# A transformer block (attention beside a mixture of experts): ScalarE normalises batches 2 to 7, turned beside the first scores; GpSimd makes the low parts of query and key of batches 3 to 7

## The chip, the cores and the metric

The kernel runs on one core of one Trainium2 chip. Its engines work side by side, each through its own list of instructions in order: TensorE (PE in the profile), VectorE (DVE), ScalarE (ACT), GpSimd (POOL), and SyncE (SP), which here only issues DMAs. Semaphores order them. The metric is the device time of one execution in microseconds (us); lower is better.

## The reference

x has 8 batches of 512 positions with 128 values. The output is the sum of x, a causal attention with 16 heads of 8, and a mixture of 8 experts with the two best taken for each token. Both branches read the same layer norm.

```python
xn = _layernorm(x)
# attention
qkv = xn @ qkv_w.T + qkv_b                     # 16 heads of 8
q, k = apply_rope(q, cos, sin), apply_rope(k, cos, sin)
scores = q @ k.T / sqrt(8), masked above the diagonal
a = softmax(scores) @ v @ out_w.T + out_b
# experts
gate_scores = softmax(xn @ gate_w); the best 2 of 8, weights made to sum to 1
h = gelu(xn @ w1[e] + b1[e]);  y[e] = h @ w2[e] + b2[e]
out = x + a + sum over the two chosen e of weight * y[e]
```

## The kernel before

All orders are written out by hand: every engine has a function whose steps stand in the order in which it runs them.

**Periods.** The attention is cut into 32 groups: 8 batches times 4 groups of 4 heads. A group's work in one go is a period, and batch n has the periods 4n to 4n + 3 (`step(b)` with i from 0 to 3). In a period TensorE goes through 6 pairs of heads and key chunks. For each pair it computes the scores of this period's group turned (into `st`, for ScalarE's exponentials, line 767) and the scores of the group two periods later (into `wk`, for VectorE's row maxima, lines 908 to 919). The maxima of a group are turned, split in two (`mrow`), and carried by SyncE through DRAM into rows of the `stack` tiles (`put_mrows`): SyncE stores them (line 447), waits until they have landed, and loads them (line 454). TensorE waits for that load ahead of a period's first pair (`mrows`, line 1242).

**Query and key.** Those of batch n + 2 are made in batch n's periods. At i = 0 (query) and i = 1 (key) TensorE projects and ScalarE evacuates two halves (line 685), and GpSimd applies the rotation in three instructions (`rope_qk`, lines 587 to 590). At i = 2 and 3 ScalarE writes the high part (`split_high`, line 736) and VectorE the low part, the difference (`split_low`, line 884); for batch 2 VectorE does both (`split_qk`). The semaphore `split` counts the low parts, two a batch. At i = 3 SyncE issues the `stack` copies of batch n + 2 for two groups, four DMAs each (line 423), and the other two groups' at the next batch's i = 0. `stack(b, i)` first waits for `split` to reach both low parts of its batch (line 438). SyncE's list in period p is: `put_mrows(p + 1)`, then the stacks, then one DMA with a piece of the experts' weights (line 510).

**The start.** VectorE measures mean and variance of each batch (`measure`), GpSimd takes the root (`root`), VectorE normalises batches 0 to 3 (line 866) and GpSimd batches 4 to 7 (line 596). TensorE turns the normalised batches (`turn_x`): 0 to 3 ahead of the first scores, 4 to 7 in period 0 (`XT_BESIDE`). Ahead of period 0 stand the scores for the maxima of groups 0 and 1 (`first_scores`), with 4 idle transposes (`KEEP`) behind each pair. GpSimd then adds the output bias to x (line 609).

**Routing.** VectorE picks experts in the periods 1 to 5. GpSimd computes each token's place in period 4 (`find_places`), and in periods 5 to 12 it issues 64 indirect DMAs that scatter the tokens into DRAM (line 644, by the list `SCATTERS`: 8, 10, 10, 6, 6, 9, 9, 6). In GpSimd's list a period's scatters stand ahead of its rotation. Between periods 15 and 16 come the experts; their results are gathered (line 651) and added in the periods from 16 on.

## Time and profile before

| what | value |
|---|---|
| median of 3 runs | 570.95 us (568.96 to 571.38) |
| the profiled execution | 572.01 us, its span 570.2 us |
| PE busy | 494.1 us (87%) |
| DVE busy | 404.2 us (71%) |
| ACT busy | 337.6 us (59%) |
| POOL busy | 224.9 us (39%) |
| mean granted clock of TensorE | 0.973 |

The span is what the profiler recorded between first and last instruction; 1.81 us of the execution lie around it. Busy shares are means over stages that differ. A granted clock of 1.00 is TensorE's upper level of 2.4 GHz, 0.50 its lower one of 1.2 GHz.

### The profile page before, as it was taken

How to read it: one execution, taken by the hardware profiler on the slowest of the kernel's cores; microseconds unless marked ns; L12 is line 12 of the kernel's file. 1: busy time of each engine (PE TensorE's matmuls, PEld its weight loads, DVE VectorE, ACT ScalarE, POOL GpSimd, SP SyncE). 2: the span in 40 equal slices, each digit the busy share in tenths (PEclk: the TensorE clock that was granted, in tenths of full speed). 3: DMA queues.
4: the chain of work that ended last, by engine and by line, in shares of the span. 5: the costliest groups of instructions: out<-in, count | busy, mean ns of one | idle time of the engine just before them, and what ended most of it. 6: DMA issues, size and time to landing. Idle time of an engine off the chain costs nothing.

```text
span 570.2 us, 13722 instructions
## 1 busy us (share of the span) xinstructions
PE 494.1 (87%) x4602; PEld 324.9 (57%) x4602; DVE 404.2 (71%) x831; ACT 337.6 (59%) x844; POOL 224.9 (39%) x238
## 2 busy tenths in 40 slices
PE   7796987787798888879999999999978988878886
PEld 5464443334444444469999999996444444444433
DVE  8978568796866767746666666665778878878833
ACT  1403465475566666656666666667766765665673
POOL 7567820268778878100000000000671583333350
PEclk9989599998999999979999999999999999999999
DMA  8310227442362263432222222220312423411121
GB/s 230 80 32 5 58 58 226 124 124 67 102 174 82 66 171 102 172 87 69 67 65 68 64 67 67 65 65 27 88 45 82 108 55 95 111 51 45 31 61 43
DMA packets 57459, 48.42 MB, mean 85 GB/s; under 512 B 8000, under 2 KB 47040, under 8 KB 57280
## 3 DMA queue, kind: packets, MB, share of 16 engines
q1 hardware_dynamic: 52064, 37.79, 23.7%
q0 software_dynamic: 4096, 8.40, 5.0%
q10 hardware_dynamic: 1248, 1.57, 1.0%
q8 instruction: 31, 0.51, 0.4%
q14 instruction: 20, 0.16, 0.1%
HBM read 17.38 MB, written 16.19 MB: 59 GB/s over the span
## 4 chain that ended last, share of the span: by engine, by line
PE 63%; DVE 25%; issue 6%; ACT 5%; DVEq 1%; ACTq 0%
PE st L1491 11%; PE po L1312 11%; PE st L1256 11%; PE st L1277 7%; PE st L1500 5%; DVE nm L919 5%; PE wk L1500 5%; DVE nm L908 4%; ACT probs L767 4%; PE wk L1294 4%; DVE nm L913 3%; PE st L1332 2%; DVE nm L915 2%; DVE xn_room L866 1%; PE wk L1268 1%
## 5 line engine op out<-in xcount | busy, mean ns | idle before, releaser
L767 ACT ACTIVATE probs<-st 128x384 f32<-128x384 f32 (+1 forms) x384 | 181.1, 523 | 133.6 <-PE st L1277 130.6
L1256 PE MATMUL st<-stack 32*128 32x512 f32 (+3 forms) x512 | 93.3, 398 | 55.1 <-DVEq L917 22.2
L919 DVE TENSOR_REDUCE nm<-wk 128x2 f32<-128x1024 f32 (+2 forms) x130 | 123.4, 953 | 23.2 <-PE wk L1294 22.1
L1256 PEld LDWEIGHTS st<-stack 32*128 32x128 f32 x512 | 44.8, 185 | 142.9 <-ACT probs L767 89.9
L814 ACT ACTIVATE scratch<-st,scratch 128x128 f32<-128x128 f32 x284 | 80.9, 367 | 50.2 <-PE st L1491 50.2
L587 POOL TENSOR_TENSOR scratch<-scratch,rope_sb 128x512 f32<-128x512 f32 x14 | 17.8, 1274 | 198.4 <-ACT scratch L685 192.1
L1268 PE MATMUL wk<-stack 32*128 32x512 f32 (+3 forms) x512 | 90.1, 388 | 2.0 <-DVE nm L919 1.9
L1312 PE MATMUL po<-probs,v_sb 128*9 128x512 f32 (+3 forms) x1024 | 88.5, 441 | 0.0
L651 POOL DMA_INDIRECT late<-y_dram,place x64 | 61.0, 953 | 65.1 <-DVE acc L1179 51.8
L1491 PE MATMUL st<-scratch 128*128 128x128 f32 x568 | 80.0, 285 | 4.1 <-ACT scratch L807 2.9
L1491 PEld LDWEIGHTS st<-scratch 128*128 128x128 f32 x568 | 70.4, 195 | 8.1 <-issue 3.5
L644 POOL DMA_INDIRECT xg_dram<-xn_room,place x64 | 62.1, 970 | 18.9 <-issue 18.9
L908 DVE TENSOR_REDUCE nm<-wk 128x2 f32<-128x512 f32 x64 | 44.3, 691 | 32.0 <-PE wk L1294 29.5
L1277 PE MATMUL st<-maskt,identb 128*128 128x128 bf16 (+1 forms) x384 | 62.2, 244 | 0.0
L1294 PE MATMUL wk<-maskb,identb 128*128 128x128 bf16 (+1 forms) x384 | 60.6, 240 | 0.0
L1130 DVE COPY scratch<-xn_room 128x516 f32 x71 | 30.4, 430 | 29.1 <-issue 26.9
L1268 PEld LDWEIGHTS wk<-stack 32*128 32x128 f32 x512 | 43.3, 185 | 4.3 <-DVE nm L919 2.7
L1277 PEld LDWEIGHTS st<-maskt,identb 128*128 128x128 bf16 x384 | 21.9, 97 | 36.4 <-issue 28.6
L1134 DVE COPY late<-w_sb 128x640 f32 x71 | 35.0, 495 | 10.0 <-DVE attn L948 0.3
L913 DVE TENSOR_REDUCE nm<-wk 128x2 f32<-128x768 f32 x30 | 28.7, 958 | 17.1 <-PE wk L1294 17.0
L1500 PE MATMUL wk<-late,scratch 128*128 128x128 f32 x288 | 38.9, 279 | 0.4 <-issue 0.4
L1500 PE MATMUL st<-late,scratch 128*128 128x128 f32 x280 | 37.0, 275 | 0.0
(143 smaller groups left out, 675.8 us busy)
## 6 DMA issues: line engine op xcount, KB each, us to landing
stack<-halves SPq DMA_DIRECT2D x93, 128.0 KB
xg_dram<-late SPq DMA_DIRECT2D x12, 384.0 KB, 4.1
late<-xg_dram SPq DMA_DIRECT2D x71, 64.0 KB, 1.8
y_dram<-scratch SPq DMA_DIRECT2D x71, 64.0 KB, 1.6
xn_room<-in_w_dram SPq DMA_DIRECT2D x1, 2064.0 KB, 7.5
acc<-in_x_dram SPq DMA_DIRECT2D x8, 256.0 KB, 4.9
w_sb<-in_w_dram SPq DMA_DIRECT2D x8, 256.0 KB
out_dram<-acc SPq DMA_DIRECT2D x7, 256.0 KB
```

Source lines behind the costliest of these rows:

```text
L644: nc.gpsimd.indirect_dma_start(xg_dram[:, :], bass.IndirectOffsetOnAxis(place[:, c, t:t + 1], 0), xn[:, t, :], None).then_inc(tokens_scatt ...
L767: nc.scalar.activation(probs[i % 2][:, 2 * gp + h, at:at + w], st[:, n % ST_BANKS, 0:w], ACT.Exp, scale=SCALE).then_inc(st_free, 1)
L814: last = nc.scalar.activation(h[k.p][:, c, :], h_ps[k.p][:, c * P:c * P + P], ACT.Gelu, bias=w1_e[k.p][:, F + c:F + c + 1])
L908: nc.vector.tensor_reduce(nm[i % 2][:, 1, g], both, AX.XY, ALU.max, negate=True).then_inc(second_tiles, 1)
L919: nc.vector.tensor_reduce(dst, src, AX.X, ALU.max, negate=True).then_inc(wk_free[w], 1)
L1256: last = nc.tensor.matmul(st[:, (n + h) % ST_BANKS, col:col + width], k[r, i_k, kt * P:kt * P + P], q[r, i_k, kt * P:S], start=piece == 0, ...
L1268: nc.tensor.matmul(out, q[r, i_q, j * P:j * P + P], k[r, i_q, 0:width], start=piece == 0, stop=False, skip_group_check=True)
L1277: nc.tensor.matmul(diag, identb[:, :], mask, start=False, stop=True, skip_group_check=True).then_inc(st_full, 1)
L1294: last = nc.tensor.matmul(diag, identb[:, :], mask, start=False, stop=True, skip_group_check=True)
L1312: last = nc.tensor.matmul(po[32 * g:32 * g + HD + 1, kt * P:S], v_sb[b.n % 2][:, kt, 4 * i + g, :], probs[i % 2][:, g, o:o + w], start=kt ...
L1491: last = nc.tensor.matmul(h_ps[k.p][:, c * P:c * P + P], w1_e[k.p][:, c * P:c * P + P], xgT[k.p][:, :], start=True, stop=True)
L1500: last = nc.tensor.matmul(y_ps[k.p][:, 0:D], h[k.p][:, c, :], w2_e[k.p][:, c * D:c * D + D], start=c == 0, stop=c == FC - 1)
```

## The change

- VectorE no longer normalises batches 2 and 3, nor GpSimd batches 4 to 7. ScalarE does all six with `Identity(scale * x + bias)`, where scale is the root and bias is `shift` = minus mean times root, which VectorE makes in two instructions (`shift_for`, for batches 2 and 3, and for 4 to 7).
- TensorE turns batches 2 to 7 inside the first scores, at six of the twelve pairs (`XT_AT`), into the `st` banks. Two idle transposes instead of four stand behind the other pairs, and write to `po`; so the first scores now wait for `ob_ready`.
- VectorE measures batches 4 to 7 in one piece ahead of the first maxima. GpSimd's roots of batches 4 to 7 stand between the two rotations of batch 1.
- The low parts of batches 3 to 7 move from VectorE to GpSimd. They stand behind the scatters and ahead of the gathers of their period. ScalarE's and SyncE's lists around them are as before.

```diff
 SCATTERS = [0] * 5 + [8, 10, 10, 6, 6, 9, 9, 6, 0, 0, 0]
-XT_BESIDE = (1, 2, 4, 5)
-POOL_NORM = 4
+VECTOR_NORM = 2
+XT_AT = ((0, 2), (0, 4), (1, 1), (1, 2), (1, 3), (1, 4))
...
-KEEP = 4
+KEEP = 2
...
-RING_PRO = [("QK"[k], h, b) for b in range(2) for k in range(2) for h in range(2)] + ["ROW"]
+RING_PRO = [("QK"[k], h, b) for b in range(2) for k in range(2) for h in range(2)]
+RING_PRO += [("XT", 2), ("XT", 3), "ROW"] + [("XT", b) for b in range(4, NB)]
...
+        shift = sb("shift", [P, NT])
...
-            if b < POOL_NORM:
+            if b < VECTOR_NORM:
                 eng.wait_ge(xn_ready, TJ * (b + 1))
             else:
-                eng.wait_ge(xn_late, TJ * (b + 1 - POOL_NORM))
+                eng.wait_ge(xn_late, TJ * (b + 1 - VECTOR_NORM))
...
-            def normalise(b):
-
-                pool.wait_ge(rstd_ready, b + 1)
-                for t in range(TJ * b, TJ * b + TJ):
-                    nc.gpsimd.tensor_scalar(xn[:, t, :], acc[:, t, :], mv[:, t, 0:1], rstd[:, t:t + 1],
-                                            ALU.subtract, ALU.mult).then_inc(xn_late, 1)
-
             rope_qk(Batch(1), 0)
+            for b in range(4, NB):
+                root(b)
             rope_qk(Batch(1), 1)
-            for b in range(POOL_NORM, NB):
-                root(b)
-                normalise(b)
             pool.wait_ge(ob_ready, 1)
             for b in range(NB):
 
                 wait_xn(pool, b)
                 t = acc[:, TJ * b:TJ * b + TJ, :]
                 nc.gpsimd.tensor_tensor(t, t, ob_sb[:, :].unsqueeze(1).to_broadcast([P, TJ, D]), ALU.add).then_inc(out_bias_added, 1)
+
+            def split_low(b, k):
+
+                pool.wait_ge(high_ready, b.at(2 * b.n + k + 1, 2))
+                nc.gpsimd.tensor_tensor(low[k], qk[:, k], high[k].bitcast(F32), ALU.subtract).then_inc(split, 1)
...
                     if i < 2 and b.n + 2 < NB:
                         rope_qk(b.plus(2), i)
+                    if i >= 2 and 0 < b.n and b.n + 2 < NB:
+                        split_low(b.plus(2), i - 2)
...
-                evac_plain(("XT", b), Batch(0), "pro" if b < POOL_NORM else None, xnT[:, S * b:S * b + S], xnT_ready, b + 1)
+                if b < VECTOR_NORM:
+                    evac_plain(("XT", b), None, "pro", xnT[:, S * b:S * b + S], xnT_ready, b + 1)
+                    return
+                n = ring(("XT", b), None, "pro")
+                act.wait_ge(st_full, n + 1)
+                act.wait_ge(st_free, n)
+                nc.scalar.activation(xnT[:, S * b:S * b + S], st[:, n % ST_BANKS, :], ACT.Copy).then_inc(xnT_ready, 1)
+                act.wait_ge(xnT_ready, b + 1)
+                act.sem_inc(st_free, 1)
+
+            def normalise(b):
+
+                act.wait_ge(shift_ready, 1 if b < 4 else 2)
+                for t in range(TJ * b, TJ * b + TJ):
+                    nc.scalar.activation(xn[:, t, :], acc[:, t, :], ACT.Identity, bias=shift[:, t:t + 1],
+                                         scale=rstd[:, t:t + 1]).then_inc(xn_late, 1)
...
-            for b in range(2, POOL_NORM):
-                evac_xt(b)
+            normalise(2)
+            normalise(3)
             act.wait_ge(ones_set, 2)
             act.wait_ge(q_zeroed, 2)
             act.wait_ge(split, 2)
             for i in range(1, NI):
                 put_pieces(nc.scalar, 0, i, (2,))
+            evac_xt(2)
+            evac_xt(3)
+            for b in range(4, NB):
+                normalise(b)
+            for b in range(4, NB):
+                evac_xt(b)
...
-                if group == 0 and pair in XT_BESIDE:
-                    evac_xt(POOL_NORM + XT_BESIDE.index(pair))
...
+            def shift_for(first, upto):
+                dve.wait_ge(rstd_ready, upto)
+                at = slice(TJ * first, TJ * upto)
+                nc.vector.scalar_tensor_tensor(shift[:, at], mv[:, at, 0], -1.0, rstd[:, at], ALU.mult, ALU.mult).then_inc(shift_ready, 1)
...
-
-            def split_low(b, k):
-
-                dve.wait_ge(high_ready, b.at(2 * b.n + k + 1, 2))
-                nc.vector.tensor_tensor(low[k], qk[:, k], high[k].bitcast(F32), ALU.subtract).then_inc(split, 1)
...
@@ -981,6 +1000,7 @@
                 src = st[0:G * TJ, n % ST_BANKS, 0:P]
                 nc.vector.tensor_copy(mrow[0][:, 0, :], src).then_inc(mrow_high_ready, 1)
                 dve.wait_ge(mrow_high_ready, 1)
+                dve.wait_ge(st_free, n)
                 nc.vector.tensor_tensor(mrow[0][:, 1, :], src, mrow[0][:, 0, :].bitcast(F32),
...
-            normalise(2)
-            normalise(3)
+            shift_for(2, 4)
             dve.wait_ge(consts_loaded, N_CONST)
             dve.wait_ge(vb_through, 1)
             nc.vector.tensor_tensor(ob_sb[:, :], po[:, 0:D], ob_sb[:, :], ALU.add).then_inc(ob_ready, 1)
-            measure(4)
-            measure(5)
+            for b in range(4, NB):
+                measure(b)
             for pair in range(PAIRS):
                 maxima(0, None, 0, pair, "pro")
+                if pair == 2:
+                    shift_for(4, NB)
             first_rows()
             for pair in range(PAIRS):
                 maxima(1, None, 1, pair, "pro")
-                if pair in (2, 4):
-                    measure(5 + pair // 2)
...
-                        if pair == 2 and i in (2, 3) and b.n + 2 < NB:
-                            (split_low if b.n > 0 else split_qk)(b.plus(2), i - 2)
+                        if pair == 2 and i in (2, 3) and b.n == 0:
+                            split_qk(b.plus(2), i - 2)
...
-                bank = fill(("XT", b), Batch(0), "pro" if b < POOL_NORM else None)
+                if b >= VECTOR_NORM:
+                    n = ring(("XT", b), None, "pro")
+                    pe.wait_ge(st_free, n + 1 - ST_BANKS)
+                    for j in range(TJ):
+                        last = nc.tensor.transpose(st[:, n % ST_BANKS, j * P:j * P + P], xn[:, TJ * b + j, :], ident[:, :])
+                    last.then_inc(st_full, 1)
+                    return
+                bank = fill(("XT", b), None, "pro")
...
                     scores(g, None, g, pair, "pro")
-                    for _ in range(KEEP):
-                        nc.tensor.transpose(st[:, (ring("ROW", None, "pro") + 1) % ST_BANKS, 0:P], ident[:, :], ident[:, :])
+                    if (g, pair) in XT_AT:
+                        turn_x(VECTOR_NORM + XT_AT.index((g, pair)))
+                    else:
+                        for _ in range(KEEP):
+                            nc.tensor.transpose(po[:, 2 * P:3 * P], ident[:, :], ident[:, :])
                     if g == 1 and pair == 0:
                         turn_first()
...
             nc.tensor.matmul(po[:, 0:D], vb_sb[:, :], wo_sb[:, :], start=True, stop=True).then_inc(vb_through, 1)
-            turn_x(2)
-            turn_x(3)
             pe.wait_ge(ones_set, 2)
             pe.wait_ge(pool_consts_set, 5)
             pe.wait_ge(maskt_set, 2)
             keep_busy(16)
+            pe.wait_ge(ob_ready, 1)
             first_scores(0)
             first_scores(1)
...
-                        if period == 0 and pair in XT_BESIDE:
-                            turn_x(POOL_NORM + XT_BESIDE.index(pair))
```

On VectorE ahead of the first maxima there stood, before (`L866` normalises, `L855` to `L860` measure a batch, `L919` is the first maximum):

```order
L894 TENSOR_TENSOR halves<-scratch,halves 128x512
L866 TENSOR_SCALAR xn_room<-acc,mv,rstd 128x128 x8
L1005 TENSOR_TENSOR ob_sb<-po,ob_sb 128x128
L855 BN_STATS stats<-acc 128x6 x4
L858 BN_AGGR mv<-stats 128x2 x4
L860 TENSOR_SCALAR rstd<-mv 128x4
L855 BN_STATS stats<-acc 128x6 x4
L858 BN_AGGR mv<-stats 128x2 x4
L860 TENSOR_SCALAR rstd<-mv 128x4
L919 TENSOR_REDUCE nm<-wk 128x2 x2
```

and there stands now (`L891` is `shift_for`, `L874` to `L879` measure, `L938` is the first maximum; of four measured batches the first and the last are shown):

```order
L913 TENSOR_TENSOR halves<-scratch,halves 128x512
L891 SCALAR_TENSOR_TENSOR shift<-mv,rstd 128x8
L1024 TENSOR_TENSOR ob_sb<-po,ob_sb 128x128
L874 BN_STATS stats<-acc 128x6 x4
L877 BN_AGGR mv<-stats 128x2 x4
L879 TENSOR_SCALAR rstd<-mv 128x4
...
L874 BN_STATS stats<-acc 128x6 x4
L877 BN_AGGR mv<-stats 128x2 x4
L879 TENSOR_SCALAR rstd<-mv 128x4
L938 TENSOR_REDUCE nm<-wk 128x2 x2
```

The eight normalising instructions are gone, one short one came, and two of the measured batches that stood between the maxima of group 1 moved ahead.

On GpSimd from period 5 to period 8 there stood, before (`L644` scatters, `L587` to `L590` rotate):

```order
L644 DMA xg_dram<-xn_room,place 9216x128 x8
L587 TENSOR_TENSOR scratch<-scratch,rope_sb 128x512
L588 TENSOR_TENSOR scratch<-scratch,rope_sb 128x512
L590 TENSOR_TENSOR scratch<-scratch 128x512
L644 DMA xg_dram<-xn_room,place 9216x128 x26
L587 TENSOR_TENSOR scratch<-scratch,rope_sb 128x512
```

and there stands now (`L642` scatters, `L588` to `L591` rotate, `L607` is a low part):

```order
L642 DMA xg_dram<-xn_room,place 9216x128 x8
L588 TENSOR_TENSOR scratch<-scratch,rope_sb 128x512
L589 TENSOR_TENSOR scratch<-scratch,rope_sb 128x512
L591 TENSOR_TENSOR scratch<-scratch 128x512
L642 DMA xg_dram<-xn_room,place 9216x128 x10
L607 TENSOR_TENSOR halves<-scratch,halves 128x512
L642 DMA xg_dram<-xn_room,place 9216x128 x10
L607 TENSOR_TENSOR halves<-scratch,halves 128x512
L642 DMA xg_dram<-xn_room,place 9216x128 x6
L588 TENSOR_TENSOR scratch<-scratch,rope_sb 128x512
```

The row of 26 scatters is now cut in three by the low parts of query and key of batch 3. The second of them stands behind 20 scatters of periods 6 and 7.

## Rows read from the trace of the kernel before

**Rows 1.** Stretches of the span: length, busy time (instructions) by engine, PEclk, DMA, GB/s.

```profile
48.84:65.81 16.97, 12.32 (x78) 7.21 (x78) 12.61 (x24) 9.09 (x18) 16.87 (x16) 0.72 0.20 49
65.81:81.96 16.15, 14.11 (x117) 6.00 (x118) 6.68 (x11) 8.64 (x17) 7.71 (x7) 0.87 0.21 51
157.26:212.58 55.32, 48.53 (x497) 24.17 (x497) 39.16 (x64) 36.98 (x75) 43.83 (x45) 1.00 0.42 121
```

**Rows 2.** Timeline, VectorE, ahead of period 0: start, us, instruction, count [idle before].

```profile
21.11 8.22 DVE L866 TENSOR_SCALAR xn_room<-acc,mv,rstd 128x128 f32<-128x128 f32 x8
...
29.46 0.86 DVE L855 BATCH_NORM_STATS2 stats<-acc 128x6 f32<-128x128 f32 x4
...
30.84 0.86 DVE L855 BATCH_NORM_STATS2 stats<-acc 128x6 f32<-128x128 f32 x4
...
34.00 2.09 DVE L919 TENSOR_REDUCE nm<-wk 128x2 f32<-128x1024 f32 x2 [1.68 <-PE wk L1294]
...
40.05 0.41 DVE L915 TENSOR_REDUCE nm<-wk 128x2 f32<-128x256 f32 x1
```

**Rows 3.** Timeline, TensorE: the bias product, and the first pairs of periods 0, 1, 2.

```profile
23.97 0.39 PE L1409 MATMUL po<-wo_sb,vb_sb 128*128 128x128 f32 x2
...
48.84 0.50 PE L1256 MATMUL st<-stack 32*128 32x512 f32 x2
...
65.81 0.79 PE L1256 MATMUL st<-stack 32*128 32x512 f32 x2 [0.41 <-DVEq L917]
...
81.96 0.49 PE L1256 MATMUL st<-stack 32*128 32x512 f32 x2 [0.45 <-ACT probs L767]
```

**Rows 4.** Two stretches of 2 us in which the granted clock is below 1.00.

```profile
30.00:32.00 2.00, 2.00 (x11) 2.00 (x10) 1.90 (x15) 0.60 (x1) 0.99 (x1) 0.50 0.00 0
...
56.00:58.00 2.00, 1.23 (x10) 0.65 (x8) 1.83 (x3) 1.20 (x3) 2.00 (x2) 0.61 0.01 4
```

**Rows 5.** Timeline, ScalarE: a half of batch 4's key in period 9, an expert evacuation.

```profile
175.13 0.69 ACT L685 ACTIVATE scratch<-st,qkb_sb 128x512 f32<-128x512 f32 x1
...
250.50 0.29 ACT L807 ACTIVATE scratch<-wk 128x128 f32<-128x128 f32 x1
```

**Rows 6.** Timeline, GpSimd: a rotation's end, first and tenth scatter behind it, next rotation.

```profile
142.10 1.60 POOL L590 TENSOR_TENSOR scratch<-scratch 128x512 f32<-128x512 f32 x1
143.86 1.01 POOL L644 DMA_INDIRECT xg_dram<-xn_room,place  x1 [0.16 <-issue]
...
155.26 0.96 POOL L644 DMA_INDIRECT xg_dram<-xn_room,place  x1 [0.30 <-issue]
...
176.43 1.28 POOL L587 TENSOR_TENSOR scratch<-scratch,rope_sb 128x512 f32<-128x512 f32 x1
```

**Rows 7.** Timeline, TensorE: the first pairs of periods 8, 9 and 13.

```profile
157.26 0.50 PE L1256 MATMUL st<-stack 32*128 32x512 f32 x2 [0.83 <-DVEq L917]
...
168.08 0.50 PE L1256 MATMUL st<-stack 32*128 32x512 f32 x2 [0.82 <-DVEq L917]
...
212.63 0.49 PE L1256 MATMUL st<-stack 32*128 32x512 f32 x2 [0.83 <-DVEq L917]
```

**Rows 8.** Timeline, SyncE's queue in periods 7 and 13: start, issue time, DMA, count.

```profile
150.45 0.32 SPq L447 DMA_DIRECT2D m_dram<-mrow  x1
151.88 1.09 SPq L454 DMA_DIRECT2D stack<-m_dram  x2
153.09 1.97 SPq L423 DMA_DIRECT2D stack<-halves  x3
...
158.40 0.59 SPq L510 DMA_DIRECT2D w_sb<-in_w_dram  x1
...
216.92 0.33 SPq L447 DMA_DIRECT2D m_dram<-mrow  x1
220.00 1.16 SPq L454 DMA_DIRECT2D stack<-m_dram  x2
```

**Rows 9.** The low parts' line: shortest, median and longest, first and last start.

```profile
L884 DVE TENSOR_TENSOR halves<-scratch,halves x10: 680/683/3096, 139.5 to 476.0; 128x512 fp32r<-128x512 f32 x10
```

More of the change, by code:

```diff
@@ L118, in slots_of @@
                 out.append("OP")
-            if n == 0 and i == 0 and p in XT_BESIDE:
-                out.append(("XT", POOL_NORM + XT_BESIDE.index(p)))
             if n == 0 and (i, p) == (1, 0):
@@ L156, in _s @@
     return [("S", i, p) for p in range(PAIRS)]
-PRO = [("XT", 0), ("XT", 1), ("V", 0), ("XT", 2), ("XT", 3)] + _s(0)
+PRO = [("XT", 0), ("XT", 1), ("V", 0)] + _s(0)
 PRO += _s(1)
@@ L312, in block_kernel @@
         xn_late = sem("xn_late")
+        shift_ready = sem("shift_ready")
         s_chain = sem("s_chain")
```

## The prediction

> **What bounds the kernel now.** I first read the stretches of the span. In periods 0 and 1 no engine is full all the time, but TensorE's granted clock averages 0.72 and 0.87, and the two periods take 16.97 and 16.15 us, against 55.32 us for five periods from 157.26 on, 11.1 each [rows 1]. In those five periods the order of load has changed: GpSimd is busy 43.8 us of 55.3, VectorE only 39.2 [rows 1], whereas over the whole span VectorE has 71% and GpSimd 39%. Then I read the timelines of two places.
>
> The start. VectorE runs without a gap from the low part of batch 0's key to the measuring, and eight normalising instructions take 8.22 us of it, while GpSimd rotates beside them [rows 2]. The first maxima start at 34.00 and the first group's end at 40.05 + 0.41 = 40.46, so six pairs take 6.46 us, one behind the other [rows 2]. Period 0 starts on TensorE at 48.84 [rows 3].
>
> GpSimd in periods 5 to 8. From the first scatter at 143.86 to the tenth at 155.26 the pitch is 11.40 / 9 = 1.27 us, though a period lasts about 11 us, and GpSimd has 10 scatters in it. 26 scatters run without any other instruction from 143.86 to the next rotation at 176.43 [rows 6]. That rotation belongs to period 8, whose first pair is at 157.26, with period 9's at 168.08 [rows 7]: GpSimd is a whole period late. Today only rotations stand behind it, and they have that much time. VectorE's low parts take 0.68 us each in the median; one took 3.10, at 139.5 [rows 9], where GpSimd was rotating.
>
> **Part 1: the start.** All times are on the clock of the trace. VectorE is free at 21.11, and the new short instruction (0.2, as short as others of a few columns) hides in the wait that is next: the bias sum needs TensorE's product, which ends at 23.97 + 0.39 = 24.36 [rows 3]. With 0.4 for the semaphore and the sum it is 24.8. Four batches are measured at 30.84 - 29.46 = 1.38 each [rows 2]: 5.5, so the first maxima start at 30.3 instead of 34.00, 3.7 earlier. Group 0 ends at 30.3 + 6.46 + 0.2 = 37.0, the first rows take some 1.4, and group 1 has 6.46 without the two measured batches between: VectorE is through at 44.8. TensorE's period 0 starts just ahead of that, at about 43.6.
>
> What has to be hidden for this: ScalarE normalises 8 tiles of 128 x 128. The nearest row is 0.29 for such a tile from PSUM [rows 5], so 2.3 us, beside VectorE's measuring; 16 more take 4.7 and six evacuations follow, beside the maxima, due at the pairs of group 1 by about 40 to 42. If a tile took 0.5, TensorE would wait some 3 us here. TensorE itself is idle from about 28 to 31.4, until the first pair of maxima frees a bank. At 30 to 32 the trace shows the clock at 0.50 behind such an idle stretch [rows 4]. Then two or three pairs and turns cost double; I take 1 us, between 0 and 3. Period 0 starts at 44.6: **4.2 us gained** (bounds 2 and 5.5).
>
> Period 0 loses the four turns, their evacuations, and the low part of batch 1 no longer runs beside GpSimd's bias adds. Its clock falls at 56 to 58 [rows 4], after TensorE had waited on VectorE. At full clock TensorE's work in it was 12.32 x 0.72 = 8.9 us [rows 1]; without the turns it is some 6.5. A later period is 55.32 / 5 = 11.1 long; this one has no weighing of values yet, so I take 10.5, with the clock at 1.00, since the bank that TensorE waited for is no longer the one with the rows. That is 16.97 - 10.5 = **6.5 us gained**, and in period 1, whose first pair, weighing and gate ran at 0.50, **2.2 us**. If the clock falls all the same, both together bring only about 2. Front: 4.2 + 6.5 + 2.2 = 12.9 us, bounds 4 and 15.5.
>
> **Part 2: the low parts.** On VectorE each is 0.68, mostly in time that the next pair's scores take anyway; without them a period gains about 0.1. I take 0.6 for the six periods behind the scatters. The long one of 3.10 is in period 6, ahead of the stall below, which absorbs it.
>
> On GpSimd a low part costs one instruction of a rotation, 1.27. It isn't this price that counts but its place. Keeping the trace's clock (the front's gain moves GpSimd, whose scatters wait for VectorE's routing, with the rest): rotation until 143.7, ten scatters until 155.26 + 0.96 = 156.2, low query 157.5, ten scatters until 170.0, low key 171.3. Before, it was there at 152.2.
>
> **Who waits.** SyncE. In period 7 its list is: rows of period 8, then the stacks of batch 3, which wait for both low parts, and only behind them, in period 8, the rows of period 9, for which TensorE waits ahead of its first pair. Before, the stacks began at 153.09 and the weights' DMA behind them ended at 158.40 + 0.59 = 158.99: 5.9 us of issuing [rows 8]. Now that is 171.3 to 177.2. Then the rows go out, are awaited, and come back: from the store to the load it takes 151.88 - 150.45 = 1.43 in a quiet stretch and 220.00 - 216.92 = 3.08 with other DMAs about [rows 8], here behind a megabyte of stacks; the load takes as long again and 0.6 to issue. That is 3.5 to 6.8, I take 5.3: period 9 starts at 182.5 instead of 168.08, **14.4 us late**.
>
> TensorE has then stood for over 10 us. Its clock will be low at first, as in [rows 4]; I take 3 us for period 9, between 0 (the waits of other engines hide it) and 6 (what period 0 took over a plain one).
>
> The same once more for batch 4. The late period 9 gives the second key half at 175.13 + 0.69 - 168.08 = 7.74 into it [rows 5, 7]: 182.5 + 7.7 + 3 = 193.2. GpSimd rotates until 197.1, scatters nine (9 x 1.27) until 208.3, low query 209.6, nine more, low key 222.1. SyncE needs the same 5.9 + 5.3: period 13 can start at 233.3. Without this second wait it would be at 182.5 + 44.55 (period 9 to 13 in the trace, [rows 7]) + 3 = 230.0. The later one decides: 233.3 - 212.63 = **20.7 us late**, bounds 16 and 26. Batch 5's low parts stand behind the last scatters and are in time, and those of batches 6 and 7 stand ahead of the gathers, whose results are used a period later.
>
> **Sum.** 572.0 - 12.9 + 20.7 - 0.6 = 579.2 against the profiled execution of 572.01 (span 570.2 and 1.81 around it). The median of the runs is 1.06 lower, so 578.1, I say **578**.
>
> **Rivals.** *The clock falls in the front all the same.* Periods 0 and 1 kept it low for some 14 us before, and the new idle stretch at 28 speaks for it, and TensorE is busy only 6.5 of 10.5 us in period 0; the missing waits speak against. The front then brings about 6: 578.1 + 6.9 = **585**.
>
> *The scatters get faster.* Of the pitch of 1.27, 0.30 is idle time that the profile calls issue [rows 6]. If it went where VectorE touches SBUF less, 20 scatters would be 6 us quicker and the next 18 another 5.4. The stall would be 9.3 and the time **567**, faster than before; it decides from a pitch under about 1.05. Against it: the pitch is the same in every row of the 26, whatever VectorE does.
>
> *The lists don't bind, and work has only left the fuller engine for the emptier one.* If SyncE's wait were off TensorE's path, there remained 570.95 - 12.9 - 0.6 - 2.4 (the long low part) = **555**. For it speaks the share over the span, 71% against 39%; against it [rows 1], where GpSimd leads in just this stretch, and the order of SyncE's list. The Trainium skill, Perfetto Trace Analysis, Identifying the Most-Contended Engine, names the engine with the highest occupancy as the one to improve first, which here favours the move. Its section Optimization Strategy says that the most contended engine may change between regimes; the trace agrees, with 43.8 us against 39.2.
>
> *A rule on the shared port.* The Trainium skill, SBUF — State Buffer, Who interferes with whom, has a VectorE instruction with two SBUF inputs wait for the end of a GpSimd one that reads SBUF, and the other way round. By that rule the 3.10 at 139.5 was such a wait, which the trace's time beside a rotation fits, and a low part on GpSimd could wait likewise. It would change the sum by under 1.
>
> **Chances.** Forecast 0.6 (its own range 572 to 584), low clock in front 0.2, faster scatters 0.1, no binding wait 0.1. A measurement of this kernel tells about 0.5% from no change: 568.1 to 573.8. Faster by more: the last two, less their upper edge, 0.18. Within: the lower edge of the forecast and the upper one of the scatters', 0.09. Slower: 0.73. The range for 8 of 10 is 569 to 588: it leaves out the case without a wait and the highest bounds.
>
> **What would show it.** In the profile after: first maxima at about 30.3; period 0 some 4 us earlier and 10.5 long, clock at 1.00 (if 0.50, the first rival). GpSimd's scatters in runs of 10 with a subtraction between, pitch 1.27. SyncE's first stack copy of batch 3 waiting for GpSimd some 14 us and more; TensorE idle for over 10 us ahead of period 9, at a low clock behind it, and again for a few ahead of period 13. If SyncE waits and TensorE doesn't, the step from one to the other is wrong; if there is no idle time on TensorE from period 8 to 13, the forecast falls.

## The result, and the profile after

The change makes the kernel slower: 586.98 us in the median (584.82 to 588.65, 4 runs) against 571.16 (568.96 to 571.97) before, a ratio of 1.028 (1.023 to 1.033). The forecast was 578. The profiled execution took 588.11, 586.2 of it span: 16.0 more than before. Of all runs below, one of the four of the front with both fills (565.23 us) was a slow one, 1.7% above the fastest of its kernel at a lower granted clock (0.959 for 0.983 to 0.991); without it that kernel's median is 556.24.

From the page of the changed kernel: TensorE's and GpSimd's busy time, the chain of work by engine, and the row of the first scores of a pair:

```profile
PE 496.0 (85%) x4566; PEld 323.2 (55%) x4566; DVE 387.6 (66%) x815; ACT 347.1 (59%) x868; POOL 224.1 (38%) x232
...
PE 63%; DVE 17%; issue 5%; ACT 5%; POOL 4%; DMA 3%; SPq 2%; DVEq 1%; ACTq 0%
...
L1275 PE MATMUL st<-stack 32*128 32x512 f32 (+3 forms) x512 | 93.8, 400 | 70.8 <-DMA stack<-m_dram 24.4
```

In the last row TensorE has 70.8 us of idle time ahead of the first scores, 24.4 of it released by SyncE's DMA of the rows. 24.4 us is two waits, as the timeline of TensorE shows (start, us, instruction, idle time before and its releaser; the third pair of first scores; the first pairs of periods 0, 1 and 2, then of 8, 9 and 13):

```profile
32.41 0.55 PE L1287 MATMUL wk<-stack 32*128 32x256 f32 x4 [2.44 <-DVE nm L938]
...
50.55 0.80 PE L1275 MATMUL st<-stack 32*128 32x512 f32 x2
...
61.89 0.50 PE L1275 MATMUL st<-stack 32*128 32x512 f32 x2 [0.55 <-ACT probs L788]
...
75.70 0.50 PE L1275 MATMUL st<-stack 32*128 32x512 f32 x2 [0.45 <-ACT probs L788]
...
147.75 0.50 PE L1275 MATMUL st<-stack 32*128 32x512 f32 x2 [0.83 <-DVEq L936]
...
176.56 0.79 PE L1275 MATMUL st<-stack 32*128 32x512 f32 x2 [18.82 <-DMA stack<-m_dram]
...
228.28 0.79 PE L1275 MATMUL st<-stack 32*128 32x512 f32 x2 [5.60 <-DMA stack<-m_dram]
```

Set against [rows 3, 7], period 2 starts 6.3 us earlier (75.70 for 81.96) and period 13 15.7 us later (228.28 for 212.63). So up to period 2 the kernel gained 6.3, and the stretch between lost 21.9; from period 13 to the end both kernels take nearly the same (357.92 and 357.57). That is the whole result: -6.26 + 21.91 + 0.35 = 16.0.

**The stall.** The list of GpSimd (first scatter of period 6, the low parts of batch 3, then the low key of batch 4), and SyncE's queue behind them:

```profile
137.29 1.01 POOL L642 DMA_INDIRECT xg_dram<-xn_room,place  x1 [0.15 <-issue]
...
149.70 1.28 POOL L607 TENSOR_TENSOR halves<-scratch,halves 128x512 fp32r<-128x512 f32 x1
...
163.54 1.27 POOL L607 TENSOR_TENSOR halves<-scratch,halves 128x512 fp32r<-128x512 f32 x1
...
214.93 1.28 POOL L607 TENSOR_TENSOR halves<-scratch,halves 128x512 fp32r<-128x512 f32 x1
```

```profile
142.78 1.09 SPq L455 DMA_DIRECT2D stack<-m_dram  x2
164.88 1.97 SPq L424 DMA_DIRECT2D stack<-halves  x3
...
170.20 0.59 SPq L511 DMA_DIRECT2D w_sb<-in_w_dram  x1
170.84 0.44 SPq L448 DMA_DIRECT2D m_dram<-mrow  x1
173.95 1.15 SPq L455 DMA_DIRECT2D stack<-m_dram  x2
...
216.27 1.97 SPq L424 DMA_DIRECT2D stack<-halves  x3
...
222.88 0.46 SPq L448 DMA_DIRECT2D m_dram<-mrow  x1
225.76 1.15 SPq L455 DMA_DIRECT2D stack<-m_dram  x2
```

The low key ends at 163.54 + 1.27 = 164.81, the first stack copy starts at 164.88, the weights' DMA has been issued at 170.79, the rows go out at 170.84, are loaded at 173.95, and period 9 starts at 176.56. From the load at 142.78 on SyncE did nothing for 21 us. The waits of its queue for a low part on GpSimd, added up over the whole span (us in total, times, longest), say the same:

```profile
SPq L360 <- POOL halves L607: 28.4, 2, 21.0
```

It is the same chain for batch 4: 216.21, 216.27, 222.88, 225.76, 228.28.

**The front.** Stretches of the changed kernel (length; busy us and instructions of PE, PEld, DVE, ACT, POOL; granted clock; DMA share; GB/s):

```profile
32.40:50.55 18.15, 17.95 (x83) 11.11 (x83) 11.46 (x17) 9.73 (x22) 13.49 (x11) 0.51 0.01 2
50.55:61.89 11.34, 9.55 (x62) 4.57 (x62) 8.93 (x15) 6.95 (x14) 2.14 (x2) 0.74 0.12 29
61.89:75.70 13.81, 12.13 (x118) 5.60 (x119) 7.20 (x13) 8.46 (x17) 5.36 (x5) 1.00 0.31 75
...
176.56:190.19 13.63, 12.71 (x97) 5.32 (x98) 7.02 (x11) 7.48 (x15) 8.47 (x9) 0.77 0.48 137
```

From the third pair of first scores at 32.41 up to period 0, TensorE runs at 1.2 GHz (0.51) and is busy for 17.95 of 18.15 us: with this work at the lower clock it has itself become the bound of the start. Before, VectorE was: the first group's maxima followed each other without a gap, [rows 2]. Two short stretches tell when the clock fell and rose again:

```profile
32.00:34.00 2.00, 1.59 (x10) 1.36 (x10) 1.68 (x3) 0.00 (x0) 2.00 (x3) 0.65 0.00 0
...
56.00:58.00 2.00, 1.77 (x19) 1.00 (x14) 1.05 (x3) 1.34 (x4) 0.00 (x0) 0.88 0.03 8
```

So it was low for 24 us, from about 32.6 to 56.5. In period 1 (61.89 to 75.70) it is at 1.00, where [rows 1] had 0.87.

### The profile page after: what moved, and what is told of

The parts are those of the page before. It is cut to its first block, busy times and chain, and to the rows that moved or that the text cites. A ratio compares the mean times of both kernels' runs of the same rounds, so it can differ in the third digit from the quotient of the medians.

```text
span 586.2 us, 13659 instructions
## 1 busy us (share of the span) xinstructions
PE 496.0 (85%) x4566; PEld 323.2 (55%) x4566; DVE 387.6 (66%) x815; ACT 347.1 (59%) x868; POOL 224.1 (38%) x232
## 4 chain that ended last, share of the span: by engine, by line
PE 63%; DVE 17%; issue 5%; ACT 5%; POOL 4%; DMA 3%; SPq 2%; DVEq 1%; ACTq 0%
PE st L1517 11%; PE po L1331 11%; PE st L1275 10%; PE st L1296 7%; PE st L1526 5%; PE wk L1526 5%; ACT probs L788 4%; DVE nm L938 4%; PE wk L1313 4%; PE st L1351 4%; POOL xg_dram L642 3%; DVE nm L927 3%; DVE nm L932 2%; PE wk L1287 2%; DVE nm L934 1%
## 5 line engine op out<-in xcount | busy, mean ns | idle before, releaser
L938 DVE TENSOR_REDUCE nm<-wk 128x2 f32<-128x1024 f32 (+2 forms) x130 | 123.5, 953 | 48.1 <-PE wk L1313 47.2
L1275 PE MATMUL st<-stack 32*128 32x512 f32 (+3 forms) x512 | 93.8, 400 | 70.8 <-DMA stack<-m_dram 24.4
L1275 PEld LDWEIGHTS st<-stack 32*128 32x128 f32 x512 | 44.8, 185 | 161.2 <-ACT probs L788 86.7
L588 POOL TENSOR_TENSOR scratch<-scratch,rope_sb 128x512 f32<-128x512 f32 x14 | 17.9, 1277 | 214.7 <-ACT scratch L685 207.6
L1287 PE MATMUL wk<-stack 32*128 32x512 f32 (+3 forms) x512 | 93.0, 400 | 3.8 <-DVE nm L938 2.4
L642 POOL DMA_INDIRECT xg_dram<-xn_room,place x64 | 62.0, 969 | 18.3 <-issue 17.9
L1313 PE MATMUL wk<-maskb,identb 128*128 128x128 bf16 (+1 forms) x384 | 62.1, 245 | 0.0
L1287 PEld LDWEIGHTS wk<-stack 32*128 32x128 f32 x512 | 44.7, 191 | 7.6 <-issue 4.5
L1296 PEld LDWEIGHTS st<-maskt,identb 128*128 128x128 bf16 x384 | 21.9, 97 | 36.6 <-issue 28.9
L1351 PE MATMUL st<-xnT,w_sb 128*128 128x512 f32 x64 | 37.6, 687 | 0.8 <-ACT xnT L690 0.8
```

Source lines behind the costliest of these rows:

```text
L642: nc.gpsimd.indirect_dma_start(xg_dram[:, :], bass.IndirectOffsetOnAxis(place[:, c, t:t + 1], 0), xn[:, t, :], None).then_inc(tokens_scatt ...
L938: nc.vector.tensor_reduce(dst, src, AX.X, ALU.max, negate=True).then_inc(wk_free[w], 1)
L1275: last = nc.tensor.matmul(st[:, (n + h) % ST_BANKS, col:col + width], k[r, i_k, kt * P:kt * P + P], q[r, i_k, kt * P:S], start=piece == 0, ...
L1287: nc.tensor.matmul(out, q[r, i_q, j * P:j * P + P], k[r, i_q, 0:width], start=piece == 0, stop=False, skip_group_check=True)
L1296: nc.tensor.matmul(diag, identb[:, :], mask, start=False, stop=True, skip_group_check=True).then_inc(st_full, 1)
L1313: last = nc.tensor.matmul(diag, identb[:, :], mask, start=False, stop=True, skip_group_check=True)
```

## Experiments

The forecast had two terms, a front that gains and a stall behind the low parts. Two kernels take them apart and two ask what the stall hangs on. Four are about the clock at the start, and two look for a place for the low parts on GpSimd. Each ratio is to the kernel before as it ran beside that kernel; its median there was 569.4 to 571.0 us.

### Each half alone

The front alone: the changed kernel, low parts back on VectorE (GpSimd's step, then VectorE's; the function `split_low` moves with it).

```diff
-                    if i >= 2 and 0 < b.n and b.n + 2 < NB:
-                        split_low(b.plus(2), i - 2)
...
-                        if pair == 2 and i in (2, 3) and b.n == 0:
-                            split_qk(b.plus(2), i - 2)
+                        if pair == 2 and i in (2, 3) and b.n + 2 < NB:
+                            (split_low if b.n > 0 else split_qk)(b.plus(2), i - 2)
```

> The change's front alone: the low parts of batches 3 to 7 are back on VectorE, all else as in the changed kernel. If the loss is the low parts' place in GpSimd's list, TensorE doesn't stand ahead of periods 9 and 13, and what is left is the front's gain, 6.3 us by the two traces (period 2 at 75.70 against 81.96): 563 to 566. If the front itself costs time (its clock was at 0.50 for 24 us), it stays above 571.

Measured: 564.7 us (560.61 to 565.2, 6 runs), ratio 0.990 (0.987 to 0.994). As the theory said. Its profiled execution is the fastest of the six, 4 us under the median, and in it the clock was low for less long than in the changed kernel's (TensorE alone: length, busy, instructions, clock, DMA share, GB/s):

```profile
28.00:30.00 2.00, 0.19 (x2) 0.50 0.20 57
...
44.00:46.00 2.00, 2.00 (x16) 0.80 0.00 1
```

The low parts alone, in the kernel before:

```diff
+                    if i >= 2 and 0 < b.n and b.n + 2 < NB:
+                        split_low(b.plus(2), i - 2)
...
-                        if pair == 2 and i in (2, 3) and b.n + 2 < NB:
-                            (split_low if b.n > 0 else split_qk)(b.plus(2), i - 2)
+                        if pair == 2 and i in (2, 3) and b.n == 0:
+                            split_qk(b.plus(2), i - 2)
```

> The kernel before with only the low parts of batches 3 to 7 moved to GpSimd, behind the scatters of their period. If their place is the loss and the front has no part in it, periods 9 and 13 start late as in the changed kernel, and the time is 571 + 22 = 593 (589 to 596). If the stall needs the front's change (the rotations or scatters displaced by it), under 580. If only the longer instruction on GpSimd counted (ten of 1.28 for 0.68), 571 to 577.

Measured: 591.04 us (590.12 to 594.29, 4 runs), ratio 1.038 (1.033 to 1.042), as expected. The same two waits stand in its trace:

```profile
181.76 0.80 PE L1258 MATMUL st<-stack 32*128 32x512 f32 x2 [17.30 <-DMA stack<-m_dram]
231.79 0.79 PE L1258 MATMUL st<-stack 32*128 32x512 f32 x2 [5.26 <-DMA stack<-m_dram]
```

Period 13 is 231.79 - 212.63 = 19.2 us later than in [rows 7], and 20.2 later when both are counted from their own period 2 (80.95 here). The stall belongs to the move of the low parts, and the halves add up: -5.8 and +20.5 make +14.7, the change as a whole +15.8.

### What the stall hangs on

First SyncE's list: the stack copies of batches 3 to 7 stand behind the rows of the next period.

```diff
-                    if i == 0 and 0 < b.n and b.n + 1 < NB:
-                        stack(b.plus(1), 2)
-                        stack(b.plus(1), 3)
+                    if b.n == 0 and i == NI - 1:
+                        stack(b.plus(2), 0)
+                        stack(b.plus(2), 1)
+                    if b.n == 1 and i == 0:
+                        stack(b.plus(1), 2)
+                        stack(b.plus(1), 3)
-                    if i == NI - 1 and b.n + 2 < NB:
-                        stack(b.plus(2), 0)
-                        stack(b.plus(2), 1)
+                    if b.n > 1 and i < 2 and b.n + 1 < NB:
+                        stack(b.plus(1), 2 * i)
+                        stack(b.plus(1), 2 * i + 1)
```

> The changed kernel with one edit in SyncE's list: from batch 3 on, the stacks of groups 0 and 1 are issued behind the rows one period later, and those of groups 2 and 3 one period later too. GpSimd's list and the low parts' lateness stay. If the loss is SyncE's list (rows stand behind a wait for a low part), the 18.8 us idle ahead of period 9 and the 5.6 us ahead of 13 go, and the time is 564 to 569. If the late low parts themselves are the loss (their groups are needed two periods on), it stays at 580 or more.

Measured: 572.02 us (568.53 to 574.88, 10 runs), ratio 1.004 (1.001 to 1.006). Some 15 of the 22 us are gone with the order of SyncE's list alone; GpSimd's list is as it was. It missed the expected 564 to 569 by 3. The trace has the reason: the waits haven't gone but moved one period on, to period 10 and period 14, where the copies now stand ahead of the rows:

```profile
171.22 0.79 PE L1278 MATMUL st<-stack 32*128 32x512 f32 x2 [6.61 <-DMA stack<-m_dram]
219.71 0.79 PE L1278 MATMUL st<-stack 32*128 32x512 f32 x2 [3.30 <-DMA stack<-m_dram]
```

Then GpSimd's list: each low part ahead of the scatters of its period instead of behind them, SyncE's list as in the change.

```diff
+                    if i >= 2 and 0 < b.n and b.n + 2 < NB:
+                        split_low(b.plus(2), i - 2)
                     if b.n < EXPERTS_AT and SCATTERS[period]:
...
-                    if i >= 2 and 0 < b.n and b.n + 2 < NB:
-                        split_low(b.plus(2), i - 2)
```

> The changed kernel with one call moved: GpSimd makes the low part of a period ahead of that period's scatters instead of behind them. The work on GpSimd is the same. Theory (the place of the low key in GpSimd's list sets the stall): in the changed kernel the low key of batch 3 ended at 164.8 and period 9 started 11.75 us later, at 176.56. Ahead of its ten scatters it would end 12.5 earlier, at 152.3, and period 9 could start at 164.05 against 158.6 without a wait: the stall before period 9 falls from 18.8 to about 5.5 us, the 5.6 ahead of period 13 goes: 587 - 12.5 - 5.6 = 569, range 565 to 573. Rival (the length of GpSimd's list, that is, having the work there at all, sets it): within 3 us of the changed kernel, 584 to 590.

Measured: 570.93 us (568.91 to 572.57, 10 runs), ratio 1.000 (0.997 to 1.002). Periods 9 and 13:

```profile
163.74 0.79 PE L1275 MATMUL st<-stack 32*128 32x512 f32 x2 [5.12 <-DMA stack<-m_dram]
212.84 0.50 PE L1275 MATMUL st<-stack 32*128 32x512 f32 x2 [3.48 <-DMA stack<-m_dram]
```

Period 9 had been forecast for 164.05 with a wait of 5.5, from nothing but the end of the low key and the 11.75 us behind it. So it is the place in the list, here by the ten scatters of 1.27 us. The wait before period 13 shrank by 2 only, where the whole 5.6 had been expected to go: the low key of batch 4 still ended as late as 200.69, though ahead of its own nine scatters, and period 13 came 12.15 us behind it.

### What makes the clock fall at the start

In the changed kernel TensorE stands twice at the start, for 1.19 us ahead of the first pair of first scores and for 2.44 us ahead of the third, where it waits for the first maxima. The front alone, with more idle transposes on TensorE in both places: 10 more ahead of the first pair of first scores (26 for 16), and 20 more behind the second (22 for 2).

```diff
-            keep_busy(16)
+            keep_busy(26)
...
-                        for _ in range(KEEP):
+                        for _ in range(22 if (g, pair) == (0, 1) else KEEP):
```

> As the front alone, with idle transposes that fill TensorE's two waits in the first scores: 26 instead of 16 ahead of them, and 22 instead of 2 behind the second pair (together some 3.7 us at 0.12 each). If the low clock from 32.6 to 56.8 is what ate the front's gain, the clock stays at 1.00 there, period 0 starts 3 to 5 us earlier and the time is 4 to 6 us under the front alone, 558 to 562. If ScalarE's sixteen tiles (6.26 us until 44.6) are the next limit, the clock is at 1.00 but the gain under 2 us. If the wait before had nothing to do with it, clock and time stay as in the front alone.

Measured: 556.74 us (556.0 to 565.23, 4 runs), ratio 0.976 (0.972 to 0.980). The clock was the loss, as the first case had it, and the price was too low: 8.0 us under the front alone, where 4 to 6 had been expected. Then only the ones ahead:

> The kernel with the front alone, with only the 10 more idle transposes ahead of the first pair of first scores (26 instead of 16) and none behind the second pair. They cover the 1.2 us in which TensorE stood just ahead of the first pair; the 2.45 us ahead of the third pair, where it waits for the first maxima, stay. Theory A (the wait for the first maxima is what brings the clock down): the clock falls to 0.50 some time behind it all the same and the time stays within 3 us of the front alone, 561 to 567. Theory B (the first gap was needed for the fall): the clock stays at 1.00 and the time is that of both fills, 555 to 559.

Measured: 561.17 us (561.08 to 563.73, 4 runs), ratio 0.986 (0.981 to 0.990): in theory A's range, but 3.5 us under the front alone where it allowed 3 (that kernel's own runs lie between 560.6 and 565.2). And only the ones behind:

> The other half: 20 more idle transposes behind the second pair alone, which cover the 2.45 us wait for the first maxima; the 1.2 us gap ahead of the first pair stays. Theory A (the wait for the first maxima brings the clock down): it stays at 1.00 and the time is that of both fills, 555 to 559. Theory B (the gap ahead of the first pair): the clock falls, and the time is 561 to 567.

Measured: 556.53 us (553.67 to 558.67, 4 runs), ratio 0.975 (0.970 to 0.980): the time of theory A. The clock, though, did what theory B had said, and fell. Short stretches of TensorE (length, busy, instructions, granted clock, DMA share, GB/s) and its rows at the third pair show how the three differ. The fill ahead alone:

```profile
31.50 0.59 PE L1285 MATMUL wk<-stack 32*128 32x256 f32 x4 [2.47 <-DVE nm L936]
...
52.00:54.00 2.00, 2.00 (x11) 0.50 0.00 0
```

The fill behind alone, with period 0:

```profile
28.00:30.00 2.00, 2.00 (x11) 0.50 0.25 72
30.00:32.00 2.00, 2.00 (x15) 0.69 0.00 0
...
43.68 0.50 PE L1273 MATMUL st<-stack 32*128 32x512 f32 x2
```

Both fills:

```profile
28.00:30.00 2.00, 1.74 (x17) 1.00 0.21 61
```

With the fill ahead, the wait of 2.47 us for VectorE's first maxima is left; the clock fell behind it, at about 31.6, and is still low at 52 to 54. With the fill behind alone, it fell at about 27.8, with TensorE in its idle transposes: only the gap of 1.31 us ahead of the first pair stood before that. It came back at about 31.3, ahead of the turns, so that only those transposes were slow. Both fills keep it at 1.00, and bring no more than the one behind the second pair. In the front alone, too, it fell at about 27.7, when the wait for the maxima was 0.4 us old. So theory A's cause isn't shown: either wait alone was followed by a fall, and which of them it takes stays open.

What the runs show is what stands behind the fall. Behind a fall into a row of idle transposes without a gap, the clock was back in 3.4 us; behind a fall into the mixed row of scores, masks and turns it took 17 us in the front alone and 24 in the changed kernel. The kernel before has both cases. It fell at about 29.2, ahead of these 16 idle transposes (TensorE's timeline, and a stretch of all engines):

```profile
30.30 3.02 PE L1369 MATMUL wk<-ident 128*128 128x128 f32 x16
```

```profile
32.00:34.00 2.00, 2.00 (x16) 1.59 (x15) 0.29 (x3) 0.00 (x0) 1.89 (x4) 0.86 0.48 110
```

and was back at about 32.6; when it fell again at 56.5, in period 0, it stayed low until about 70. The change took such a row away from behind the fall: its 16 idle transposes now run ahead of the wait. What I can't say is why the clock stays low for so long in the mixed row: it fills TensorE nearly all the time at 0.50, as the profile counts it.

That the clock is what the forecast of the change lacked was then tested on the whole changed kernel, low parts and stall included, with the 20 transposes behind the second pair as the only edit:

> The whole changed kernel, low parts and all, with nothing but the 20 more idle transposes on TensorE behind the second pair of first scores. Theory (the front term of the forecast failed by the clock alone, the stall is a term of its own that adds to it): the front alone gained 564.7 - 556.5 = 8.2 us by these transposes, so 587.0 - 8.2 = 578.8, range 576 to 582, which is what the forecast had said for the changed kernel; first maxima at about 29, period 0 at about 43, and the stalls before periods 9 and 13 still there (about 18 and 6 us). Rival (GpSimd and SyncE bind from the front on, so that an earlier front only lengthens the stall): 584 or more.

Measured: 578.8 us (577.68 to 580.04, 4 runs), ratio 1.015 (1.011 to 1.019): the value of the theory, and the number forecast for the change without them. Here the clock stayed at 1.00 from 20 to 60 us, though the gap ahead of the first pair was there (1.07 us). Periods 0, 1, 2, 9 and 13:

```profile
42.27 0.50 PE L1275 MATMUL st<-stack 32*128 32x512 f32 x2
...
51.99 0.49 PE L1275 MATMUL st<-stack 32*128 32x512 f32 x2 [0.46 <-ACT probs L788]
...
65.80 0.50 PE L1275 MATMUL st<-stack 32*128 32x512 f32 x2 [0.46 <-ACT probs L788]
...
169.27 0.80 PE L1275 MATMUL st<-stack 32*128 32x512 f32 x2 [19.43 <-DMA stack<-m_dram]
...
219.92 0.79 PE L1275 MATMUL st<-stack 32*128 32x512 f32 x2 [5.23 <-DMA stack<-m_dram]
```

That both numbers agree so closely is in part luck. Against the kernel before as it ran beside it (569.39) the loss is 9.4 us, for 7 in the forecast. And by the trace, counted as above, the front gained 16.2 us, or 15.3 without the 0.9 by which this execution started earlier, for 12.9 in the forecast, and the stretch from period 2 to 13 lost 23.5, for 20.7: two errors of opposite sign. The stall is 1.5 us longer than in the changed kernel, so the rival may have a small part in it.

### Is there a place for the low parts on GpSimd?

All mends in one: low parts ahead of the scatters, stack copies behind the rows, both fills.

> The changed kernel with all three mends: low parts ahead of the scatters, SyncE's stack copies behind the rows of the next period (as in the kernel with later stacks), and 10 + 20 more idle transposes on TensorE around the second pair of first scores. Theory: no wait is left at periods 9, 10 and 13, so what remains is the kernel with the front alone and the idle transposes (556.7), less the low part of 3.06 us beside a rotation on VectorE in period 6 and its contention: 552 to 556, faster than every kernel so far. Rival (low parts on GpSimd cost by contention or by its full list wherever they stand): 560 or more.

Measured: 560.43 us (556.8 to 563.5, 6 runs), ratio 0.983 (0.979 to 0.988). The theory missed; the rival's number came. The waits at periods 9, 10 and 13 are gone, but in period 14 there is a new one. ScalarE, and then TensorE:

```profile
214.26 0.63 ACT L760 ACTIVATE halves<-scratch 128x512 fp32r<-128x512 f32 x1 [3.55 <-POOL scratch L594]
...
215.32 0.79 PE L1278 MATMUL st<-stack 32*128 32x512 f32 x2 [2.56 <-ACT probs L791]
```

ScalarE stands for 3.55 us ahead of the high part of batch 5's query, since GpSimd rotates it only behind its last scatter; TensorE waits for the exponentials behind it, and this period takes 16.36 us (206.50 to 222.86), where a plain one takes 11. Four low parts, 5.1 us, had been put ahead of that rotation. So I kept only those of batch 3 on GpSimd, those of batches 4 to 7 on VectorE, with only the fill behind and the stack copies as they were (the edit against the kernel with all mends, GpSimd's part of it):

```diff
-                    if i >= 2 and 0 < b.n and b.n + 2 < NB:
+                    if i >= 2 and b.n == 1:
                         split_low(b.plus(2), i - 2)
```

> Front of the change with the 20 idle transposes behind the second pair; low parts of batch 3 alone on GpSimd, ahead of its scatters, those of batches 4 to 7 on VectorE as before; SyncE's stack copies behind the next period's rows. Theory (in the fully mended kernel the low parts of batch 4 pushed GpSimd's rotation of batch 5 behind its last scatter to 214, for which ScalarE's high part waited 3.55 us and TensorE 2.6 with 1.5 of low clock behind it): two low parts less on GpSimd before it are 2.5 us, plus 1.2 to 2 of earlier routing; the wait goes nearly, period 6 loses 1.4 and periods 8 to 11 some 0.4: 553 to 556.5, the same as or up to 3 us under the kernel with the filled front alone (556.5). Rival (what made the fully mended kernel slower is the later stack copies on SyncE): 559 or more.

Measured: 558.98 us (557.18 to 564.46, 6 runs), ratio 0.982 (0.978 to 0.986). A miss again, between the theory's upper end and the rival's lower one, and its trace bears out neither price. The wait has only moved to batch 4, in period 10, and it isn't one of SyncE's:

```profile
168.00 0.63 ACT L760 ACTIVATE halves<-scratch 128x512 fp32r<-128x512 f32 x1 [2.60 <-POOL scratch L594]
...
169.06 0.50 PE L1283 MATMUL st<-stack 32*128 32x512 f32 x2 [1.61 <-ACT probs L791]
```

Set beside the trace of the front with the fill behind, periods 6 and 7 together are 3.2 us shorter (22.5 for 25.7), where VectorE no longer has a low part that took 3.17 us beside a rotation of GpSimd, and period 10 is 3.2 us longer (15.0 for 11.8). So the move of batch 3 seems to gain something, and the wait takes it back; the later stack copies differ too, and no run separates them.

In the five orders tried, what is added to GpSimd's list from period 5 to 12 comes out as a wait of SyncE for a low part or of ScalarE for a rotation. Other tables of scatters weren't tried. The fastest kernels of this study have the low parts on VectorE: 556.5 and 556.7 us, 2.5% under the kernel before. Against the 559.0 of the last one that is no clear difference: the intervals of their ratios overlap.

## Why the prediction was right or wrong, point by point

- **First maxima at 30.3**: 31.14, by VectorE's timeline:

```profile
22.20 0.69 DVE L913 TENSOR_TENSOR halves<-scratch,halves 128x512 fp32r<-128x512 f32 x1
...
31.14 2.08 DVE L938 TENSOR_REDUCE nm<-wk 128x2 f32<-128x1024 f32 x2
```

  In this execution the low part of batch 0's key ended at 22.20 + 0.69 = 22.89, for 20.50 + 0.69 = 21.19 in the kernel before:

```profile
20.50 0.69 DVE L894 TENSOR_TENSOR halves<-scratch,halves 128x512 fp32r<-128x512 f32 x1
```

  That is 1.7 of a later start, in work that the change doesn't touch; in the other traces with this front it ended between 20.3 and 22.0. Less that, the maxima came at 29.4, 0.9 earlier than forecast.
- **Period 0 starts 4.2 us earlier**: this step failed, by its term for the clock. Period 0 started at 50.55, 1.7 later than before, so by the same correction it gained nothing; the bounds were 2 and 5.5. The clock was given 1 us (0 to 3) for "two or three pairs and turns", and it was low for all the turns and pairs from 32.6 on. The stretch of [rows 4] on which this leaned, 30 to 32, shows the clock over the 16 idle transposes of before, which the change had put ahead of the wait. In the kernel with the transposes behind the second pair, where it stayed at 1.00, period 0 started at 42.27, or at 43.2 with the 0.9 that its own start was early; 43.6 had been forecast without the clock. So the term that was put at 1 us measured 50.55 - 1.7 - 43.2 = 5.7. The other traces agree. From the end of that low part to period 0 it is 27.7 us in both kernels compared here, 26.3 to 28.5 in the four others with the new front and no fill behind, and 22.0 to 23.7 in the five with it.
- **ScalarE's tiles at 0.29 each**: one every 6.26 / 16 = 0.39, by this row of its timeline (each is 0.48 long, so they overlap):

```profile
38.37 6.26 ACT L716 ACTIVATE xn_room<-acc,shift,rstd 128x128 f32<-128x128 f32 x16
```

  The nearest row had its source in PSUM, these have both ends in SBUF. Still they aren't what set the end: with the clock up, period 0 came early with the same tiles.
- **Period 0 lasts 10.5 with the clock at 1.00 (6.5 gained)**: 11.34, since the clock rose only inside it (0.74): 5.6 gained. With the clock up, 51.99 - 42.27 = 9.7, less than the 10.5 forecast for that.
- **Period 1 gains 2.2**: 2.3 (13.81 for 16.15). Right.
- **The front together, 12.9**: 0.0 + 5.6 + 2.3 is 8.0 unrounded, and less the 1.7 of the late start 6.3. This is the size that was wrong. The first rival's number ("brings about 6", 585, chance 0.2) came close, but not for its reason: it kept the 4.2 ahead of period 0 and took nearly all from periods 0 and 1 (2 for 8.7). Measured is the reverse, 0.0 ahead and 8.0 in the two periods, with the clock at 0.74 and 1.00. That the sums agree is luck. What spoke for it in the forecast was the idle stretch ahead of 31 us and the two low stretches of [rows 4]; what I held against it, missing waits in period 0, bears on period 0 alone and not on the turns ahead of it.
- **The stall**: low key of batch 3 to period 9, 5.9 + 5.3 = 11.2 forecast, 164.81 to 176.56 = 11.75 measured. With 6.3 added, for the clock of the trace of before, period 9 came at 182.8 for 182.5, and took 2.8 more than the same period before (13.63 for 10.83), where 3 had been forecast. Period 13 came at 234.5 for 233.3: 21.9 late for 20.7. Right in mechanism and place, and 1.2 off in size.
- **0.6 from splits off VectorE**: not to be seen; from period 13 on both kernels take the same within 0.4.
- **The pitch of the scatters** stayed 1.27, so the second rival is out; TensorE waited, so the third is out too.

The miss adds up: 1.7 (late start) + 4.9 (front, 12.9 for 8.0) + 1.2 (stall) + 0.6 (splits) + 0.4 (the end) = 8.8, and the span was 586.2 for 577.4. Of the 4.9, 4.2 lies ahead of period 0 (5.7 of the clock for 1, less 0.4 of other errors), and most of the rest in period 0, where the clock was still low at first. The forecast change, 7 us, was the difference of terms of 13.5 and 20.7, so a miss of this size in one of them was enough to double it.

The chain, not the shares of the page, was the thing to read. GpSimd went from 39% to 38% and VectorE from 71% to 66%, and TensorE still lost 24.4 us to waits behind an engine that is idle for more than half of the span. The low part itself takes 1.27 us there and 0.68 on VectorE, [rows 9]. The Trainium skill, GPSIMD Engine Reference, Engine selection, has two-input elementwise work on GpSimd at about half of VectorE's speed; this case's trace agrees with 1.87. By that price alone the ten moved instructions would add 12.7 us to an engine with 360 us to spare.

## What to carry to other kernels

Price a move between engines by what stands ahead of it in the new engine's list and by who waits in order for its result: 1.3 us of work behind 20 scatters, ahead of a queue that carries other engines' data, cost 22 us. When a front is shortened so that TensorE waits where it did not, or goes from such a wait into a dense row of small work, price that row at 1.2 GHz throughout, as it ran here for 17 to 27 us, and try a few idle instructions in the wait first: 20 of them were worth 8 us here. A full stretch of a half-idle engine is to be looked for by windows before anything is moved into it.

## What of the hardware was not expected

- The granted clock stayed at 0.50 for 24 us (32.6 to 56.5) while TensorE was counted busy nearly throughout, 17.95 of 18.15 us up to period 0. In the kernel with the front alone, the same code at a start 2.6 us earlier, it was low for 17 us, from 27.7 to 44.8. With 22 transposes in one row it was back within 3.4 us.
- A gap of 1.1 to 1.6 us ahead of the first pair, with the fill behind the second, was followed by a fall of the clock in two executions (27.8 in one kernel, 28.0 in another) and by none in the third, the changed kernel with the transposes.
- ScalarE normalised 128 x 128 tiles from SBUF to SBUF at one every 0.39 us, 0.48 us each, where one evacuation of that size from PSUM had been 0.29 us long, [rows 5].
